# Newton's first root and the means' sum of the layer norm in a PSUM bank

**Trace summary.** One profiled execution on the slowest core, in us unless ns is written; L12 is line 12 of the kernel. 1 busy time (PEld: TensorE's weight loads), 2 busy tenths in 40 slices (PEclk: granted clock), 3 DMA queues, 4 the chain that ended last, 5 costly groups with the idle time before them and its releaser, 6 DMA issues.

```text
span 1565.7 us, 25606 instructions
## 1 busy us (share of the span) xinstructions
PE 1520.5 (97%) x6805; PEld 1256.2 (80%) x6805; DVE 1384.9 (88%) x1894; ACT 1358.4 (87%) x1768; POOL 1282.1 (82%) x546
## 2 busy tenths in 40 slices
PE   6889999999999999999999999999999999999996
PEld 5778888888888888788888888788888888888885
DVE  8979999799979999699997999699997999889993
ACT  6779989889889988798898889798889988988882
POOL 2469888798879888698887988698887988888883
PEclk9999999999999999999999999999999999999998
DMA  9686555665556555475556555565554755565551
GB/s 324 226 283 216 189 192 199 178 222 188 189 200 197 200 193 188 148 223 199 194 201 182 195 196 200 179 188 190 198 199 169 222 192 198 192 196 189 194 182 28
DMA packets 104815, 306.80 MB, mean 196 GB/s; under 512 B 5168, under 2 KB 38192, under 8 KB 104768
## 3 DMA queue, kind: packets, MB, share of 16 engines
q1 hardware_dynamic: 96400, 297.82, 54.5%
q0 software_dynamic: 8368, 8.42, 3.6%
HBM read 281.02 MB, written 25.20 MB: 196 GB/s over the span
## 4 chain that ended last, share of the span: by engine, by line
PE 50%; issue 17%; ACT 14%; DVE 14%; DMA 2%; DVEq 1%; POOL 1%; ACTq 0%; SPq 0%; POOLq 0%
PE psum L931 15%; PE psum L937 15%; PE psum L933 15%; ACT psum L443 11%; DVE ring L710 10%; PE psum L889 3%; DVE psum L727 2%; ACT p_hi L465 2%; DMA ring<-adj_t 1%; PE psum L980 1%; PE psum L970 1%; POOL p_lo L337 1%; ACT acc L490 1%; DVE ring L631 1%; DVEq L710 1%
## 5 line engine op out<-in xcount | busy, mean ns | idle before, releaser
L337 POOL TENSOR_TENSOR p_lo<-ring,p_hi 128x1024 fp32r<-128x1024 f32 x512 | 1234.0, 2473 | 199.4 <-ACT p_hi L465 196.8
L710 DVE SCALAR_TENSOR_TENSOR ring<-psum,f,ring 128x512 f32<-128x512 f32 x1022 | 720.8, 746 | 111.8 <-ACT psum L443 106.3
L931 PE MATMUL psum<-p_hi,node_hi 128*128 128x512 f32 x2048 | 804.0, 393 | 3.5 <-ACT acc L490 1.9
L933 PE MATMUL psum<-p_hi,node_lo 128*128 128x512 f32 x2048 | 800.1, 391 | 0.0
L443 ACT ACTIVATE psum<-r_buf,neg_f,f 128x512 f32<-128x512 f32 x1022 | 751.9, 766 | 6.3 <-issue 6.2
L465 ACT ACTIVATE p_hi<-ring 128x1024 fp32r<-128x1024 f32 x511 | 541.5, 1060 | 118.5 <-PE psum L937 117.8
L727 DVE TENSOR_TENSOR psum<-psum,ring 128x1024 f32<-128x1024 f32 x504 | 616.2, 1223 | 0.1
L937 PE MATMUL psum<-p_lo,node_hi 128*128 128x512 f32 x2048 | 557.8, 391 | 0.0
L931 PEld LDWEIGHTS psum<-p_hi,node_hi 128*128 128x128 f32 x2048 | 387.2, 189 | 86.4 <-ACT acc L490 4.9
L937 PEld LDWEIGHTS psum<-p_lo,node_hi 128*128 128x128 f32 x2048 | 385.6, 188 | 81.5 <-POOL p_lo L337 0.9
L933 PEld LDWEIGHTS psum<-p_hi,node_lo 128*128 128x128 f32 x2048 | 386.9, 189 | 79.1
(11 more groups left out here) (77 smaller groups left out, 252.3 us busy)
## 6 DMA issues: line engine op xcount, KB each, us to landing
ring<-adj_t SPq DMA_DIRECT2D x256, 1024.0 KB, 4.8
x_sb<-x SPq DMA_DIRECT2D x16, 512.0 KB, 5.7
out<-ring SPq DMA_DIRECT2D x16, 512.0 KB, 3.0
x_plus_hw<-ring SPq DMA_DIRECT2D x16, 512.0 KB, 4.0
out<-acc POOLq DMA_DIRECT2D x7, 1024.0 KB, 14.0
r_buf<-r_rows SPq DMA_DIRECT2D x7, 512.0 KB, 5.5
out<-ring POOLq DMA_DIRECT2D x2, 512.0 KB, 6.2
wx<-w SPq DMA_DIRECT2D x1, 256.0 KB, 4.0
```

What stands on the lines that cost most here:

```text
L337: nc.gpsimd.tensor_tensor(p_lo[:, k % LS, :], ring_f[:, k, :], p_hi[:, k % HS, :].bitcast(F32), ALU.subtract).then_inc(p_lo_ready, 1)
L710: nc.vector.scalar_tensor_tensor(out=ring_f[:, k, columns], in0=psum[:, W0 + half, :], scalar=f1[:, bass.ts(jt, 1)], in1=ring[:, k, column ...
L931: nc.tensor.matmul(psum[:, bank, :], node_hi[:, jt, features(bank)], p_hi[:, jt % HS, columns(bank)], start=(jt == 0), stop=False)
L933: nc.tensor.matmul(psum[:, bank, :], node_lo[:, jt, features(bank)], p_hi[:, jt % HS, columns(bank)], start=False, stop=False)
```

**Starting point.**

| what | value |
|---|---|
| time, median of 3 runs | 1568.44 us (1568.27 to 1570.04) |
| the profiled execution, its own time | 1567.33 us |
| its span in the trace | 1565.7 us |
| TensorE busy, share of the span | 1520.5 us, 97% |
| VectorE busy | 1384.9 us, 88% |
| VectorE busy, 37.50 to 81.50 us | 42.63 us of 44.00 |
| TensorE busy in the same stretch | 39.16 us |
| DMA engines, busy share there, and from 99 to 110 us | 0.67 and 0.97 |
| granted clock, 37.50 to 99 us, and from 99 to 110 us | 1.00 and 0.69 |
| L601 in the trace: count, least, median and most | 16: 146, 1274, 1791 ns |
| L601 starts at 19.92 (0.15 us long), and then 12 times | 23.74 (first) to 79.78 us (last) |

**Computes.**

```python
def _layernorm(x, axis=-1, eps=1e-5):
    m = jnp.mean(x, axis=axis, keepdims=True)
    v = jnp.var(x, axis=axis, keepdims=True)
    return (x - m) / jnp.sqrt(v + eps)

node = jnp.maximum(_layernorm(x, axis=-1), 0.0)
h = node @ W                                  # W: 256 x 256
s1, s2 = h @ a[:256, 0], h @ a[256:, 0]
e = jax.nn.leaky_relu(s1[:, None] + s2[None, :], negative_slope=0.01)
e = jnp.where(adj > 0, e, -9e15)
return x + h + jax.nn.softmax(e, axis=1) @ node
```

**Change tried.**

`rs0` (the first root) and `mean_sum` move from SBUF to bank 2 of PSUM, and L601 and L605 exchange operands: L601 computes -0.5 * rs0 * var_eps instead of -0.5 * rs0 * rs0, and L605 multiplies by rs0 instead of var_eps. Instructions, waits and their order stay.

```diff
--- before.py
+++ after.py
@@ -81,8 +81,7 @@
         stats = sb("stats", [P, G, 6], F32)
         rstd = sb("rstd", [P, XS, G], F32)
         shift = sb("shift", [P, XS, G], F32)
-        nrm = sb("nrm", [P, 5, G], F32)
-        mean_sum = sb("mean_sum", [P, 2, G], F32)
+        nrm = sb("nrm", [P, 4, G], F32)
         var_eps = sb("var_eps", [P, 2, G], F32)
         std = sb("std", [P, 2, G], F32)
         denom = sb("denom", [P, 2, TB], F32)
@@ -107,7 +106,10 @@
         products = r_buf[:, 0, :].rearrange("p (n f) -> p n f", f=F)
         r_turned = r_buf[0:T, 1, 0:P]
         r_cols = tmp[:, 1, :]
-        mean_diff, squares, square_diff, rs0, newton = (nrm[:, n, :] for n in range(5))
+        mean_diff, squares, square_diff = (nrm[:, n, :] for n in range(3))
+        newton = nrm[:, 3, :]
+        rs0 = psum[:, 2, 0:G]
+        mean_sum = psum[:, 2, G:3 * G].rearrange("p (s k) -> p s k", k=G)
         s1, s2 = s_cols[:, :, 0], s_cols[:, :, 1]
 
         out_tail = ring_f[:, 0:2, :].rearrange("p s (t f) -> p (s t) f", f=F)
@@ -598,11 +600,11 @@
                     nc.vector.reciprocal(rs0, std[:, s % 2, :]).then_inc(newton_done, 1)
                 elif n == 1:
                     dve.wait_ge(newton_done, g * 4 + 1)
-                    nc.vector.scalar_tensor_tensor(out=newton, in0=rs0, scalar=-0.5, in1=rs0, op0=ALU.mult,
-                                                   op1=ALU.mult).then_inc(newton_done, 1)
+                    nc.vector.scalar_tensor_tensor(out=newton, in0=rs0, scalar=-0.5, in1=var_eps[:, s % 2, :],
+                                                   op0=ALU.mult, op1=ALU.mult).then_inc(newton_done, 1)
                 elif n == 2:
                     dve.wait_ge(newton_done, g * 4 + 2)
-                    nc.vector.tensor_tensor(newton, newton, var_eps[:, s % 2, :], ALU.mult).then_inc(newton_done, 1)
+                    nc.vector.tensor_tensor(newton, newton, rs0, ALU.mult).then_inc(newton_done, 1)
                 elif n == 3:
                     dve.wait_ge(newton_done, g * 4 + 3)
                     nc.vector.scalar_tensor_tensor(out=rstd[:, s, :], in0=newton, scalar=1.5, in1=rs0, op0=ALU.add,
```

**After the run.** About level: a run takes 0.42% less time than it did.

| | before | after |
|---|---|---|
| time, median (lowest to highest, 6 runs each) | 1569.94 us (1568.27 to 1570.61) | 1563.84 us (1557.54 to 1565.88) |
| the profiled execution, its own time | 1567.33 us | 1565.88 us |
| its span | 1565.7 us | 1564.2 us |
| last transpose of the scores starts (L911, after: L913) | 95.74 us | 88.79 us |
| VectorE busy | 1384.9 us | 1371.5 us |

The ratio of after to before is 0.9958, with a 95% interval of 0.9939 to 0.9977: the kernel became 6.6 us faster by the ratio (1569.94 x 0.0042). The diff takes out one line and adds three above the body, so L601 of before is L603 of after, L577 is L579, L631 is L633, L889 is L891 and L317 is L319.

A forecast was written before the change was run, and what follows sets the result against it. VectorE was taken to bound the prologue, with TensorE taking over at 4.37 us a group. Eleven groups' 7.9 us less 0.7 us for gaps gave 1568.4 - 7.2 = 1561.2 us, between 1559.6 and 1564.4.

The forecast's parts named there:

- The cause: two SBUF operands while GpSimd is busy: Prologue, L601: with both operands in SBUF it stands until GpSimd's L317 ends, about 1.2 us in each of 12 groups.
- TensorE takes over at 4.37 us a group: Prologue: VectorE would need about 4.1 us a group instead of 5.09, so TensorE's own 4.37 us sets the pace.
- TensorE's wait for VectorE: Prologue before the change: TensorE was said to wait 0.66 us for VectorE's L631 in every group.
- 14 us taken from VectorE: Prologue: removing about 1.2 us of standing from each of 12 groups frees some 14 us of VectorE time.
- The next instruction with two SBUF operands stands 0.25 us in each group: Prologue, L577: moved from 46.17 to about 44.97, ahead of L317's end at 45.21, it should stand 0.25 us.
- Eleven groups gain 0.72 us each, and gaps take off 0.7 us: Prologue: 11 x (5.09 - 4.37) = 7.9 us gained, less an estimated 0.7 us where neither engine runs without gaps.
- 7.9 had been the bound: Prologue: gain of 11 groups going from 5.09 to 4.37 us each, before 0.7 us is taken off.
- the 5.09 us of the prediction: Prologue before the change: time of a group, from L601 starts between 23.74 and 79.78 us over 11 groups.
- Tail and main loop move forward unchanged: After the prologue's groups: its tail and the main loop only shift earlier, so 1568.4 - 7.2 = 1561.2 us.
- The way to a slower kernel: First adjacency loads: closer stores delay them, gain waited away, low clock costs 3.4 us, giving 1572 us; slower had chance 0.03.

**Why the prediction was right, and where its steps were off.**

The main cause of the measured gain is that VectorE's second Newton instruction no longer stands behind GpSimd. It has four elements per partition and takes 0.14 to 0.16 us by itself. Before, it read two SBUF operands and was issued while GpSimd ran its subtraction of 2.36 us; in 12 of 16 groups it then lasted 1.05 to 1.79 us and ended with GpSimd. With one operand in PSUM it takes at most 0.161 us in all groups. The prologue ended 6.95 us earlier, and the kernel went from 1569.94 to 1563.84 us (ratio 0.9958, 0.9939 to 0.9977); 1561.2 us had been predicted, with a range of 1559.6 to 1564.4.

Point by point:

- **The cause: two SBUF operands while GpSimd is busy.** This held, by three runs that part it from the rest. With the exchanged operands alone and all tiles in SBUF the kernel took 1568.52 against 1568.25 us, and the instruction still stood 1.27 us in the median. With the first root alone in PSUM it took 1561.34 against 1568.25 us, the whole gain. With nothing in PSUM and only GpSimd's subtraction started later it took 1562.27 against 1568.04 us. So neither the formula nor PSUM as a place is needed; what counts is that no VectorE instruction with two SBUF operands meets GpSimd's subtraction. The Trainium skill, page "SBUF — State Buffer", section "Who interferes with whom", says that a VectorE instruction with two SBUF inputs contends with a GpSimd instruction that reads SBUF, and that the one issued second is blocked until the first is through. The traces agree: the second Newton instruction ended at 45.24 us and GpSimd at 45.21, and with the means' sum back in SBUF the shift instruction ended at 73.77 and GpSimd at 73.75. In all seven traces 48 such instructions stood, and each ended 0.02 to 0.03 us behind GpSimd.
- **TensorE takes over at 4.37 us a group.** This held: 4.36 us between the same products of two groups, where it had been 5.09 us on average, and VectorE waits for TensorE now. TensorE's wait for VectorE, put at 0.66 us in every group, had been 6.0 us in eleven groups, 0.55 us on average; it is 1.1 us in all now. TensorE's pace is why 14 us taken from VectorE bring only half of that: its busy time fell from 1384.9 to 1371.5 us, by 13.4 us.
- **The next instruction with two SBUF operands stands 0.25 us in each group.** This was off, with no effect on the sum. It lasted 0.29 us once and 0.19 us once; elsewhere it came behind GpSimd's end. The prediction moved VectorE's instructions forward and left GpSimd where it was, but once TensorE sets the pace, VectorE waits for it between the last `take_h` of one group and the first of the next, and GpSimd starts off the former, earlier against the rest.
- **Eleven groups gain 0.72 us each, and gaps take off 0.7 us.** The total was about right, but partly by luck. From the first to the twelfth Newton step inside this stage it was 56.04 us before (23.74 to 79.78) and 49.2 us after (23.82 to 73.0), which is 6.9 us less, where 7.9 had been the bound. The first groups added nothing to it: VectorE came earlier to the fifth group, group 4, and then waited 2.26 us for the store of group 0 to leave the ring's buffer, and it began its addition for group 4 at 37.43 us, where it had been 37.37. In all seven traces, of slow and quick prologues, that addition begins between 36.4 and 38.2 us. The 6.9 us came in the eight groups behind it, and at more than 0.72 us each: 4.34 us a group (37.43 to 72.18) where it had been 5.20 (37.37 to 78.98); the 5.09 us of the prediction was an average with the quicker first groups. In a second run of the same kernel the wait was 1.09 us, and the prologue ended 7.95 us earlier than before.
- **Tail and main loop move forward unchanged.** This is the step that missed. In the first trace the main loop lost 5.2 us of granted clock more than before: 5.2 instead of 3.4 us at its start, and 3.4 us at the last two turns of blocks, where the trace of before has 1.00. A second trace of the same kernel had no such excess at the start and at one of these turns, lost more at two others, and its span was 1558.6 us instead of 1564.2. Over 27 timed runs of the kernel before (two sets) the mean granted clock was 0.9867, over ten of the changed kernel 0.9861; by that an estimate of the change's own part is 1 us (0.0006 x 1565), which is within the scatter of the runs. So the excess of the first trace is for the most part not the change's doing; the low stretches differ from run to run of one program, and the time goes with them. In a set of 19 runs the kernel before took from 1566.71 us, at a mean clock of 0.988, to 1573.19 us, at 0.984. The Trainium skill, page "TensorE: Matmul & The Clock Gate", section "What's actually happening", says that the window in which the chip looks at the engine runs freely and doesn't begin with the kernel, so that the cost varies with the run; the two traces of one program agree. A time of one profiled execution could have shown a gain of 1.5 us or of 7.
- **The way to a slower kernel.** Stores packed closer were to delay the first adjacency loads, so that the gain is waited away. No trace shows that. The DMA engines' share rose from 0.66 to 0.79 in the prologue (37.5 to 75 us), but in the 12 us around the main loop's start it was 1.02 before (96 to 108 us) and 1.02 in both traces after (89 to 101 and 88 to 100 us). From the last transpose to the main loop's first product it was 4.35 us before and in the second trace, and 5.58 us in the first, where more of this stretch was at the low clock; with the exchanged operands alone, and so with the old slow prologue, it was 5.42 us, and the low clock lasted longer there too. Nor does the wait for group 0's store come from closer packing: that store was issued at 26.95 us before and at 26.82 after. What changed is how early VectorE wants its buffer back.

The gain by medians was 6.1 us (six runs of each kernel) and 6.9 us (19 of before, four of the changed one), against 7.2 predicted. Of the 2.6 us between 1561.2 and 1563.84 us, 1.5 us is the kernel before, whose median rose from 1568.44 to 1569.94 us with three more runs. The prologue gave 6.95 and 7.95 us in the two traces, so its gain was sized right; that the rest is the clock of the runs fits the two traces, but wasn't tested apart.

**What to carry to other kernels.**

A VectorE instruction of four elements that lasts over a microsecond here was waiting, though the profile calls it busy. Where you meet one, set its end beside the end of GpSimd's instruction, and count its SBUF operands. The cure can be one operand in an idle PSUM bank, or GpSimd's work begun some 4 us later, as here; either must cover each two-operand instruction in GpSimd's shadow, as the wait goes to the next one that meets it. The gain stops at the pace of the next engine, here 4.36 us a group, so read that pace from a stretch in which it already rules. And a fixed event on the way, here a store that left its buffer at 36 to 38 us, takes back what was gained ahead of it.

**What the runs showed of the hardware.**

- The stand goes to whichever two-operand instruction comes first in GpSimd's shadow, whatever its form: `scalar_tensor_tensor` up to 1.79 us, `tensor_tensor` 2.07, 2.28 and 2.29 us. The end gives it away: in 48 cases it came 0.02 to 0.03 us behind GpSimd's. One-operand instructions of the same size weren't held: a `reciprocal` took 0.16 us in the middle of GpSimd's subtraction.
- Four elements per partition cost the same from PSUM and SBUF: 0.14 to 0.16 us for the second Newton instruction with the root in PSUM, and 0.14 to 0.16 us with both in SBUF where it met no GpSimd instruction.
- At the third and the sixth turn of the blocks TensorE stood idle for 2.8 to 3.2 us, waiting for ScalarE, and there the granted clock fell to 1.2 GHz in all seven traces; that cost 1.7 to 5.1 us a turn. At the five other turns TensorE was nowhere idle for 1 us, and the clock fell in 18 of 35 cases, for 1.7 us each, not at the same turns in two runs of one program. Over a whole span the clock lost was 19.0 to 25.5 us in the seven traces.
